# One normalisation pass with a stretch factor, scanned slot numbers and half-precision slot tables in a graph-plus-experts kernel

**Profile.** How to read it: one execution, slowest core, us unless ns; L and a number is a source line. 1 busy time by engine, 2 the same in 40 slices (tenths; PEclk the granted TensorE clock), 3 DMA queues, 4 the chain that set the end, 5 groups by cost and what they waited for, 6 DMA issues and landing times. The chain is left out here.

```text
span 1185.0 us, 20155 instructions
## 1 busy us (share of the span) xinstructions
PE 902.5 (76%) x5615; PEld 603.3 (51%) x5615; DVE 725.4 (61%) x1862; ACT 352.6 (30%) x1036; POOL 568.7 (48%) x560
## 2 busy tenths in 40 slices
PE   5899992676666666676677676564699997999994
PEld 2455541344434434444444344453588776788783
DVE  4697762666656666666555554768466665566662
ACT  3232320001010010101100000650367676576772
POOL 1000002777777777777777775003244444344442
PEclk9999996666666676666566765556899999999997
DMA  6544441444444444444443333730033232233332
GB/s 209 212 163 160 178 168 63 140 141 143 146 138 145 137 145 138 144 145 140 144 125 106 105 105 102 245 105 0 19 51 51 47 49 48 37 51 48 49 49 24
DMA packets 69581, 130.79 MB, mean 110 GB/s; under 512 B 11291, under 2 KB 43827, under 8 KB 69351
## 3 DMA queue, kind: packets, MB, share of 16 engines
q0 software_dynamic: 30672, 69.11, 23.6%
q1 hardware_dynamic: 38102, 60.20, 15.0%
q10 hardware_dynamic: 704, 0.19, 0.1%
HBM read 89.71 MB, written 39.75 MB: 109 GB/s over the span
## 5 line engine op out<-in xcount | busy, mean ns | idle before, releaser
L730 POOL DMA_INDIRECT gathered<-y_table,row_idx x415 | 408.3, 984 | 320.6 <-POOLq L220 194.4
L748 PE MATMUL p_sum<-gathered,hot_w 128*128 128x256 f32 x830 | 369.3, 597 | 185.0 <-DVE hot_w L757 137.6
L748 PEld LDWEIGHTS p_sum<-gathered,hot_w 128*128 128x128 f32 x830 | 220.6, 293 | 333.5 <-DVE hot_w L757 242.5
L769 DVE TENSOR_TENSOR acc<-p_sum,acc 128x256 f32 x415 | 175.9, 424 | 219.5 <-PE p_sum L748 215.4
L1247 PE MATMUL p_h<-xe_h,w1h 128*128 128x128 f16 x896 | 175.9, 221 | 9.7 <-issue 6.6
L1247 PE MATMUL p_h<-xe_h,w1l 128*128 128x128 f16 x896 | 175.9, 221 | 0.0
L1247 PE MATMUL p_h<-xe_l,w1h 128*128 128x128 f16 x896 | 175.8, 221 | 0.0
L1258 PE MATMUL p_y<-w,h_h 128*128 x448 | 172.2, 385 | 2.7 <-DVE h_l L1319 2.7
L1208 ACT ACTIVATE h<-p_h,params 128x128 f32<-128x128 f32 x448 | 127.8, 368 | 97.9 <-PE p_h L1247 97.8
L757 DVE TENSOR_SCALAR hot_w<-iota_row,dst_rel,weight 128x128 f32<-128x128 f32 x415 | 147.1, 356 | 15.7 <-PEq L220 15.7
L330 PE MATMUL p_y<-wgh,xt 128*128 128x512 f16 x400 | 130.6, 389 | 6.4 <-DVE xt L468 3.6
(11 more groups left out here) (228 smaller groups left out, 923.6 us busy)
## 6 DMA issues: line engine op xcount, KB each, us to landing
y_table<-ystage SPq DMA_DIRECT2D x48, 512.0 KB, 2.6
wstage<-in_L_ffn_W SPq DMA_DIRECT2D x64, 256.0 KB, 2.8
gathered<-y_table,row_idx POOLq DMA_INDIRECT x415, 2.8
out<-acc SPq DMA_DIRECT2D x5, 640.0 KB
xn_table<-xn SPq DMA_DIRECT2D x5, 640.0 KB, 3.3
x_in<-in_x SPq DMA_DIRECT2D x4, 640.0 KB, 5.4
wg<-in_L_gnn_W SPq DMA_DIRECT2D x8, 256.0 KB, 6.5
xs<-in_x SPq DMA_DIRECT2D x1, 1280.0 KB
```

The source lines that it names most:

```text
L730: pool.indirect_dma_start(out=gathered[:, p % RING, :], out_offset=None, in_=y_table[:, :], in_offset=bass.IndirectOffsetOnAxis(ap=row_idx ...
L748: pe.matmul(p_sum[p % SUMS][:, 0:D], hot_w[:, p % HOTS, :], gathered[:, p % RING, :], start=True, stop=True).then_inc(summed, 1)
L769: V.tensor_tensor(here, p_sum[p % SUMS][:, 0:D], here, ALU.add).then_inc(added, 1)
```

**Old kernel.**

| | before |
|---|---|
| median of 3 executions (lowest, highest) | 1187.63 us (1187.12, 1189.65) |
| the profiled execution: its time, its span | 1186.74 us, 1185.0 us |
| mean granted TensorE clock | 0.781 |
| busy over the span | PE 76%, DVE 61%, POOL 48%, ACT 30% |
| gathers' last addition to `acc` ends | 736.9 us |
| reads of the first two groups of `x` issued | 737.2 us |
| last group's logits written | 794.7 us |
| first product of the count matrices starts | 801.2 us |
| first gather of expert rows issued | 837.3 us |
| first expert product starts | 842.85 us |
| DVE in one group of five: residual, bn_stats, bn_aggr | 1.48, 1.73, 0.45 us |
| DVE in one unit of the slot loop: tile one-hots, row one-hots, weighted one-hots | 0.44, 0.81, 0.90 us |
| ACT, one tile: square with its sum, copy out of PSUM | 0.41, 0.37 us |
| experts, 864 to 1170 us: PE busy, DVE busy, granted clock | 296.5, 192.1 of 306 us, 0.99 |

**Task.**

```python
x = x + _L0_gnn_ref(_layernorm(x), W, W_root, bias, edge_index, edge_type_8)   # 3125 x 256, ends in relu
x = x + _L0_ffn_ref(_layernorm(x)[None], Wr, br, ln_g, ln_b, W1, b1, W2, b2)[0]

def _L0_ffn_ref(x, ...):                       # 8 experts, hidden 1024, the best 2 of each row
    logits = xt @ Wr + br                      # xt is the once-normalised row
    top_p, top_idx = top_k(softmax(logits), 2)
    weights = top_p / top_p.sum(axis=-1, keepdims=True)
    xn = (xt - mean(xt)) * rsqrt(var(xt) + 1e-5)    # normalised a second time
    xe = xn * ln_g[e] + ln_b[e]
    y = gelu(xe @ W1[e] + b1[e]) @ W2[e] + b2[e]
    out = sum of weights * y over the two experts chosen
```

**Modification.** The second normalisation is folded into the first: the rows are normalised once, with 1/sqrt(v + eps(v + eps)), and the logits, made from these rows, are multiplied by the ratio `stretch` of the two roots. ScalarE writes the rows; the squares and sums over them are gone. The root of the next group is issued among the evictions of the present one. `x` of the first two groups is read at the end of the gathers' block, `b2_rows` in the experts' block. The choice is made in two parts (20 tiles, then 5), in the block of the normalisation. Running sums are tensor_tensor_scan in place of doubling steps and of single additions, rounding is done by adding and subtracting a large constant, the count and slot products take f16, and the gate weights are no longer put through the slot product: they are stored behind each row in `xn_table` (8 more columns), come with the gather, and DVE copies the expert's one out.

```diff
-    xn_table = nc.dram_tensor("xn_table", (NT * P, D), F32).ap()
+    xn_table = nc.dram_tensor("xn_table", (NT * P, D + NX), F32).ap()
...
+                    for g in range(2):
+                        sp.dma_start(x_in[:, g, :, :], row_group(g * TG, TG, x)).then_inc(x_in_loaded[g], 16)
...
-                    load(0)
-                    load(1)
-                    sp.dma_start(b2_rows[:], a["L0_ffn_b2"].partition_broadcast(P)).then_inc(b2_loaded, 16)
...
+                    sp.wait_ge(gate_ready, 1)
+                    sp.dma_start(row_group(0, NT, xn_table)[:, :, D:D + NX], gate[:]).then_inc(gate_stored, 16)
...
                 @block.scalar
                 def _(act):
+                    def normalize(g, t):
+                        nc.scalar.activation(xn[:, g % 2, t, :], acc[:, g * TG + t, :], ACT.Identity,
+                                             bias=shift[:, g % 2, t:t + 1], scale=rstd[:, g % 2, 1, t:t + 1]).then_inc(xn_ready, 1)
+                    def keep(g, t):
+                        n = g * TG + t
+                        act.wait_ge(turned, n + 1)
+                        wait_from_first(act, tile_logit, n - 3)
+                        nc.scalar.activation(xn_t[:, n % 4, :], p_turn[n % 2][:, 0:D], ACT.Copy).then_inc(kept, 1)
+                    root(0)
+                    for g in range(NG):
+                        act.wait_ge(shift_ready, g + 1)
+                        wait_from_first(act, xn_stored[g % 2], 16 * (g // 2))
+                        normalize(g, 0)
+                        for t in range(1, TG):
+                            normalize(g, t)
+                            keep(g, t - 1)
+                            if t == TG - 2 and g + 1 < NG:
+                                root(g + 1)
+                        keep(g, TG - 1)
                     act.wait_ge(gap_ready, 1)
                     nc.scalar.activation(ratio[:], gap[:], ACT.Exp).then_inc(ratio_ready, 1)
+                    for u in range(2 * NG):
+                        act.wait_ge(tile_hots, u + 1)
+                        wait_from_first(act, hots_used, u - 1)
+                        for t in range(TG):
+                            no = u // 2 * TG + t
+                            ins = nc.scalar.activation(slot_hot[:, u % 2, t, 1, :], slot_hot[:, u % 2, t, 0, :], ACT.Copy,
+                                                       scale=tok_c[:, no:no + 1])
+                        ins.then_inc(token_hots, 1)
...
                 @block.vector
                 def _(dve):
+                    def moments(g):
+                        ...
+                        link(dve, V.tensor_scalar(var_eps[:, g % 2, 0, :], mv[:, g % 2, :, 1], EPS, None, ALU.add))
+                        V.scalar_tensor_tensor(var_eps[:, g % 2, 1, :], var_eps[:, g % 2, 0, :], EPS, mv[:, g % 2, :, 1],
+                                               ALU.mult, ALU.add).then_inc(var_ready, 1)
+                    residual(0)
+                    moments(0)
+                    for g in range(NG):
+                        if g + 1 < NG:
+                            residual(g + 1)
+                        roots(g)
+                        if g + 1 < NG:
+                            moments(g + 1)
+                    dve.wait_ge(iotas_ready, 5)
+                    logits_of(0, 0, EARLY_T)
+                    link(dve, choose(0, EARLY_T))
+                    logits_of(1, EARLY_T, NT)
+                    choose(EARLY_T, NT).then_inc(chosen_ready, 1)
+                    ...
+                    link(dve, V.tensor_tensor_scan(scan[:].rearrange("p e t -> p (e t)"), not_first[:].rearrange("p e t -> p (e t)"),
+                                                   p_tot[:, 0:flat], 0.0, ALU.mult, ALU.add))
+                    V.tensor_tensor(place[:], scan[:], p_later[:, 0:flat].rearrange("p (e t) -> p e t", e=NX), ALU.subtract)
+                    link(dve, V.tensor_scalar(rounded[:], scan[:, :, NT - 1], 63.5, 1.0 / P, ALU.add, ALU.mult))
+                    link(dve, V.tensor_scalar(tiles_f[:], rounded[:], BIG, BIG, ALU.add, ALU.subtract))
+                    link(dve, V.tensor_tensor_scan(end_e[:], ones[:, 0:NX], tiles_f[:], 0.0, ALU.mult, ALU.add))
+                    ...
+                    for u in range(2 * NG):
+                        k, tiles = u % 2, slice(u // 2 * TG, (u // 2 + 1) * TG)
+                        wait_from_first(dve, hots_used, u - 1)
+                        V.tensor_tensor(slot_hot[:, k, :, 0, :], iota_slot[:].unsqueeze(1).to_broadcast([P, TG, ST]), ...)
+                        V.tensor_tensor(row_hot[:, k, :, :], iota_row[:].unsqueeze(1).to_broadcast([P, TG, P]), ...)
+                        if u == 0:
+                            ...  # one_more, wk, and gate[:], 128 x 25 x 8
...
@@ the experts' part, apply_ln and weigh
             dve.wait_ge(turned, s + 1)
             wait_from_first(dve, xe_ready, s)
+            V.tensor_copy(gate_now[:, s % 4:s % 4 + 1], rows[:, par, ds(expert + D, 1)]).then_inc(gate_kept, 1)
...
-            V.tensor_scalar(y[:, par, :], y0[:], slot_w[:, ds(s, 1)], None, ALU.mult).then_inc(y_ready, 1)
+            V.tensor_scalar(y[:, par, :], y0[:], gate_now[:, s % 4:s % 4 + 1], None, ALU.mult).then_inc(y_ready, 1)
```

More of the change, by code:

```diff
@@ L682, in build, with row_group @@
         w2 = sb("w2", [P, 2 * NX, HC // 2, 2, D], F16)
+        TG = 5
+        NG = NT // TG
+        assert NT == TG * NG and NG % 2 == 1 and NG >= 3
+        def row_group(t, n, ap):
+            return ap[ds(t * P, n * P), :].rearrange("(t p) d -> p t d", p=P)
+        x_in = sb("x_in", [P, 2, TG, D], F32)
+        x_in_loaded = [sem("x_in_loaded0"), sem("x_in_loaded1")]
         with ExitStack() as s3:
@@ L791, in build, with arr @@
         slot_add = sb("slot_add", [P, ST], F32)
-        slot_w = sb("slot_w", [P, ST], F32)
         tile_expert = sb("tile_expert", [P, ST], I32)
-        b2_rows = sb("b2_rows", [P, NX, D], F32)
         b2_loaded = sem("b2_loaded")
[L796 to L802, removed]
-        with ExitStack() as s4:
[L806 to L817, removed]
+        with ExitStack() as s4:
+            def arr(name, shape, dt=F32):
+                return sb(name, [P] + list(shape), dt, s4)
+            xn = arr("xn", [2, TG, D])
+            xn_t = arr("xn_t", [4, D])
+            stats, mv = arr("stats4", [TG, 6]), arr("mv4", [2, TG, 2])
+            var_eps, std, rstd = (arr(n, [2, 2, TG]) for n in ("var_eps4", "std4", "rstd4"))
+            shift, stretch = arr("shift", [2, TG]), arr("stretch", [NT])
+            iota_e, iota_slot, trash = arr("iota_e", [NX]), arr("iota_slot", [ST]), arr("trash", [1])
+            later_h, ones_h = arr("later_h", [P], F16), arr("ones_h", [P], F16)
+            not_first = arr("not_first", [NX, NT])
+            valid, far, tok_c = (arr(n, [NT]) for n in ("valid", "far", "tok_c"))
+            hot_k = arr("hot_k", [2, NT, NX])
+            top = [arr(f"top{k}", [NT]) for k in range(2)]
+            rest, both, gate = (arr(n, [NT, NX]) for n in ("rest", "both", "gate"))
+            which, gap, ratio, one_more = (arr(n, [NT]) for n in ("which", "gap", "ratio", "one_more"))
+            wk = arr("wk", [2, NT])
+            chosen = arr("chosen", [NX, NT], F16)
+            rounded, tiles_f, end_e, begin_e = (arr(n, [NX]) for n in ("rounded", "tiles_f", "end_e", "begin_e"))
+            where = arr("where", [2, NT])
+            scaled, slot_no, slot_tile, slot_row = (arr(n, [2, NT]) for n in ("scaled", "slot_no", "slot_tile", "slot_row"))
+            expert_f, expert_c = arr("expert_f", [ST]), arr("expert_c", [ST])
+            x_in_f = x_in[:].rearrange("p b t d -> p (b t d)")
+            HALF_N = float(N // 2)
+            assert N // 2 + P < 2048
+            ended = x_in_f[:, 0:ST * NX].rearrange("p (s e) -> p s e", e=NX)
+            FREE, LN = ST * NX, NT * NX
+            lower_than, cand = (x_in_f[:, FREE + n * LN:FREE + (n + 1) * LN].rearrange("p (t e) -> p t e", e=NX) for n in (0, 1))
+            scan, place, place2 = (x_in_f[:, FREE + n * LN:FREE + (n + 1) * LN].rearrange("p (e t) -> p e t", e=NX) for n in (2, 3, 4))
+            place_k = x_in_f[:, FREE + 5 * LN:FREE + 7 * LN].rearrange("p (k t e) -> p k t e", k=2, e=NX)
+            row_hot, slot_hot = arr("row_hot", [2, TG, P], F16), arr("slot_hot", [2, TG, 2, ST], F16)
+            used, token = arr("used", [ST]), arr("token", [ST])
+            unused = arr("unused", [ST])
@@ L854, in _ @@
[L854 to L925, removed]
@@ L927, in _ @@
-                @block.tensor
-                def _(pe):
-                    pe.wait_ge(rows_loaded, 32)
-                    for g in range(NG):
-                        def turn(t):
-                            pe.wait_ge(xr_ready, TG * g + (t + 1))
-                            if t < 2:
-                                wait_from_first(pe, kept, TG * g)
-                            else:
-                                pe.wait_ge(kept, TG * g + (t - 1))
```

(131 more changed lines are left out.)

154 lines of the change are left out of this document (45 added, 109 removed).

**Forecast.** No engine was taken to bound the changed stage; its engines wait in a ring. Gains of about 4.0 (start), 15 (normalisation), 10 (choice, sums) and 5 us (slot loop) make 34, less 1.5 given back: 1155 us, range 1148 to 1164.

**Effect.** Faster: a run takes 2.7% less time than it did.

The changed kernel took 1157.93 us in the median of four executions (1152.63, 1155.80, 1160.06 and 1210.53 us) against 1187.51 us before. The one of 1210.53 us ran at a mean granted clock of 0.709 where the others had 0.777 to 0.786, and the ratio to before, 0.9732 with a 95% interval of 0.9691 to 0.9774, leaves it out. The forecast was 1155 us, 1148 to 1164.

What follows compares the result with a forecast made beforehand.

Steps and rivals of the forecast that it cites:

- The normalisation: Normalisation stage: without the squares, 7 us, five groups of about 5.8 us and a tail; 37.5 us for 52.7, 15 less.
- The wait for x: Start of the stage: DVE, which waited 4.5 us for x, starts about 4.0 us sooner with x read during the gathers.
- the step that failed: Normalisation: PE fed without gaps gets the full clock, as in the slot loop after 4.8 us, halving its 7 us a group.
- the case that came: Normalisation: PE stays at clock 0.50, the stage loses some 8 us of the gain, 1163 us; no separate chance given.
- 1.4 us a tile: Normalisation: PE needs about 1.4 us a tile, 7 us a group, at clock 0.50, and half of that at full clock.
- a ring that closed once per group: Normalisation before: ACT, PE and DVE wait for one another once per group, 9.2 us; no engine busy over 38 of 53 us.
- Choice and sums: Last logits to slot loop, 18.9 us before: 20 tiles' choice hides; 3.3, 1 and 4.4 us remain, 10 less.
- Slot loop: Slot loop to read_now: DVE unit 1.9 to about 1.3 us, gate 1.9 and expert table 1.7 added; 22.8 to 17.5 us.
- Experts: Expert part: unchanged, as PE is its limit and one DVE copy per slot fits in DVE's idle time.
- 1.5 us given back for gaps and contention: Whole kernel: 1.5 us taken off the 34 us of summed gains, for gaps and DMA contention, with no stage named.
- The forecast's strongest way to end slower: Experts: copy from the gathered row delays xe, PE waits 0.7 us in 56 slots, 39 us, 1194 us; slower 0.03 overall.
- The sum: Whole kernel: stage gains sum to 34 us, 1.5 us given back, 1155 us predicted; chance of faster 0.96.

**Why the prediction was right, and where it was not.**

The main cause of the measured gain (ratio 0.973, 30 to 32 us) is that one stage, in which nothing else runs, became shorter in all its parts: from the first residual to the first read of the slot table it took 94.5 us before and 65.7 us after. The normalisation gave 13.2 us, the choice 2.6, the sums 7.0, the slot loop 5.9, and the wait for `x` ahead of it another 3.9. With the normalisation and the early `x` alone the kernel took 1170.9 us, which is about half of the gain, and every later stage up to the experts was as long as before to 0.3 us. The last addition of the gathers came 3.1 us later than before and the first expert product 1.1 to 1.4 us later after the stage, so that less of the 32.6 us reached the end: 26.7 us between the two profiled executions, 30 to 32 us between the medians.

- **The wait for x.** Forecast 4.0 us less; it was 3.9 us. With the first reads put back at the head of the stage it was 4.94 us again from the last addition to the first residual and the kernel took 1159.9 us, against 1156.7 us for the change.
- **The normalisation.** Forecast: 37.5 us where 52.7 had gone, because PE, fed without gaps, would get the full clock within a few us, as it had in the slot loop before. This is the step that failed. PE was fed with gaps of no more than 0.5 us, 9.69 of 10 us busy between 770 and 780 us, and the granted clock was 0.50 from 744 us to the end of the stage. The group of five tiles took 6.34 us where 5.8 were expected, PE's 1.17 us a tile and a gap of 0.5 us at the seam. The stage came out at 39.4 us, so the step was mis-sized by 1.9 us only, because DVE is nearly as slow: with half of the logit products left out, DVE was the limit, with 5.32 us a group, and the slot loop began 3.8 us sooner. As an estimate from this run, 3.8 us is also about the most that a faster PE could have given here. For the case that came, the clock staying at 0.50, the forecast had named some 8 us of loss and 1163 us; the loss was 1.9 us and the times 1157.9 and 1156.7. The reason lies in its 1.4 us a tile for PE at half clock, a sum of busy times of weight loads: by that price five groups take 35 us, and with the 7 us ahead of them and the tail the stage would have been 43.5 us. Loads and products overlap, and a tile took 1.17 us from start to start.
- **Why the pass is so much shorter.** The forecast read the pass before as a ring that closed once per group, and the trace of before bears it out (lines below): the root waited, by way of DVE's sums, for the last square of the group in front, the first row of the next group was written 2.4 us behind the root, and from root to root it took 9.19 us. In the change the period is 6.34 us, for the squares with their sums are gone (0.60 us a tile on ScalarE from start to start), and so is DVE's own pass over the rows (1.70 us a group). How the 13.2 us divide among these was not run apart. The place of the new root matters too: with the root of the next group issued behind the last eviction instead of among them, PE stood still 1.86 us between groups and the stage took 45.7 us, 6.3 us more. That is what the early place protects, and not a share of the 13.2 us: in the kernel before, the root stood ahead of three evictions, but behind the squares.
- **Choice and sums.** Forecast 8.7 us for 18.9; it was 9.3. The choice for 20 tiles did hide behind PE. The missing 0.6 us lie in the choice of the last five tiles, 4.1 us for 3.3, while products and sums took 5.2 us for 5.4. DVE reached the last five 0.5 us late, because the f16 `chosen` of the first 20 tiles (160 elements) took 0.87 us where its neighbours took 0.32 to 0.33. It is written in another order than memory's, and one of the sums' instructions reads so, 400 elements of place times one-hot, 1.00 us where the same count took 0.57 before. That the order is the cause was not run apart; f16 as such is not, for 640 row one-hots took 0.81 us in f32 before and 0.82 us in f16.
- **Slot loop.** Forecast 17.5 us; it was 16.9. The forecast gave the reason as DVE's dropped third one-hot (a unit of 1.9 us falling to 1.3; measured 1.92 and 1.25). That is only a part: with the slot product in f32 and nothing else changed the loop took 21.4 us, 4.5 of the 5.9 us gone, as PE at half clock set the pace of the first units and the longer product held up the two buffers behind them. The size was nearly right and the reason incomplete: without the half-precision product most of DVE's shorter work would have been lost.
- **Experts.** Forecast: unchanged, with 1.5 us given back for gaps and contention somewhere. From the first read of the slot table to the first expert product it took 1.1 to 1.4 us longer. The part behind that was 342.2 us before and 340.7 to 343.9 us in the kernels after, with the same work in each, and one DVE copy per slot cost nothing that can be seen. The forecast's strongest way to end slower, that this copy would make PE wait 0.7 us in each of 56 slots, did not come: slots follow one another 5.56 to 5.57 us apart (median) in both.
- **Gathers.** Not in the forecast: in the trace after, the last addition came 3.1 us later than before. It isn't the early reads of `x`, for with them put back it came at 740.5 us as well. Whether the change has a hand in it stays open, as there is only one trace of the kernel before.
- **The sum.** That the total came out near 1155 us is in part luck. The normalisation fell 1.9 us short and choice and sums 0.6, the slot loop gave 0.6 more, and the 1.5 us given back without a place happened to cover the 1.1 to 1.4 us ahead of the experts.

The ring of the pass before, around one root (the last square of a group, the first of DVE's sums, the root, the first row of the next group):

```profile
771.19 0.42 ACT L922 ACTIVATE dst_rel<-xr 128x256 f32<-128x256 f32 x1
...
771.73 0.17 DVE L874 TENSOR_SCALAR mean<-total 128x5 f32<-128x5 f32 x1 [0.70 <-ACT dst_rel L922]
...
772.54 0.21 ACT L909 ACTIVATE std<-var_eps 128x10 f32<-128x10 f32 x1 [0.84 <-DVE var_eps L877]
...
774.93 0.59 ACT L917 ACTIVATE xr<-acc,shift,rstd 128x256 f32<-128x256 f32 x1
```

Where the 1.1 to 1.4 us ahead of the first expert product went can be read, but was not tested apart. Before and after, the first gather of rows and the first transpose of them:

```profile
837.29 0.97 POOL L1156 DMA_INDIRECT rows<-xn_table,read_now  x1 [3.88 <-ACT read_now L1189]
...
840.17 0.29 PEld L1234 LDWEIGHTS p_x<-ident,rows 128*128 128x128 f32 x2 [5.14 <-DMA rows<-xn_table,read_now]
```

```profile
806.73 0.35 SPq L1157 DMA_DIRECT2D b_rows<-in_L_ffn_b  x1
...
807.76 0.97 POOL L1167 DMA_INDIRECT rows<-xn_table,read_now  x1 [66.68 <-SPq L1154]
...
811.58 0.29 PEld L1245 LDWEIGHTS p_x<-ident,rows 128*128 128x128 f32 x2 [6.73 <-DMA rows<-xn_table,read_now]
812.42 0.15 DVE L1303 COPY gate_now<-rows 128x1 f32 x1 [5.95 <-PE p_x L1245]
```

The gather takes 3.8 us to PE instead of 2.9 us. It runs beside the 1 MB read of `b2_rows` (the line named `b_rows`), which the change had moved to just there; and DVE's copy of the gate, 0.15 us, stands ahead of the scaling. The kernel that had only the new normalisation and the early `x`, with the old place of this read, the shorter rows and no copy, needed 6.43 us for the whole step; all kernels with the rest of the change 7.45 to 8.13 us. The longer rows are a less likely cause than the read: over all 56 gathers of expert rows the median from issue to landing is 2.8 us before and after.

**What to carry to other kernels.**

Where a stage runs by itself, look for the instruction that closes its ring, and ask where in its engine's order it stands: a 0.2 us root put three places further back cost 6.3 us. In a loop over two buffers two units can't take less than the steps of one unit added up (here 0.45, 1.27 and 1.37 us, measured 3.2 for two), however short the longest step is; after shortening one engine's step, price this ring again before taking the credit. And don't count on a faster TensorE clock because another stage got one: price the stage at both clocks, from start to start where loads and products overlap, and see which engine comes next.

**What the runs showed of the hardware.**

TensorE's clock did not rise in the normalisation although PE was busy for 9.4 to 9.7 of 10 us with f32 transposes and products of 8 columns; it stayed at 1.2 GHz (0.50) in every kernel here, also with half of the logit products. In the slot loop it stayed at 0.50 with f16 products (PE busy 6.47 of 15.37 us) and rose to 2.4 GHz in the kernel that differed by f32 products there (PE busy 3.64 of 4.00 us before it rose). In the experts it rose to 2.4 GHz 3 to 5 us behind the first product. There it could fall again: the first and the second trace of the changed kernel, windows from the first expert product on,

```profile
814.40:817.40 3.00, 3.00 (x27) 2.94 (x28) 0.88 (x3) 0.20 (x1) 0.95 (x1) 0.50 0.00 0
817.40:820.40 3.00, 1.90 (x26) 1.72 (x23) 0.00 (x0) 2.71 (x7) 0.00 (x0) 0.86 0.22 51
820.40:823.40 3.00, 2.17 (x15) 1.44 (x16) 1.81 (x3) 2.30 (x8) 0.00 (x0) 0.71 0.00 0
823.40:826.40 3.00, 3.00 (x27) 2.43 (x26) 0.88 (x3) 0.49 (x2) 0.95 (x1) 0.72 0.17 45
```

```profile
814.50:817.50 3.00, 2.95 (x26) 2.89 (x27) 0.88 (x3) 0.20 (x1) 0.95 (x1) 0.50 0.02 5
817.50:820.50 3.00, 2.23 (x27) 2.05 (x24) 0.00 (x0) 2.65 (x7) 0.00 (x0) 0.75 0.18 45
820.50:823.50 3.00, 2.11 (x24) 1.65 (x25) 1.79 (x4) 2.35 (x8) 0.00 (x0) 1.00 0.00 0
823.50:826.50 3.00, 3.00 (x39) 2.35 (x37) 1.32 (x6) 1.96 (x6) 0.95 (x1) 1.00 0.15 45
```

show the same program once with the clock back at half for some 3 us and once without: the second and third slots took 8.05 and 6.18 us in the one and 7.16 and 5.50 in the other, 1.6 us of the 3.15 us by which the two differ behind the first expert product.

An indirect gather's issue on POOL takes 0.95 us, but more than 1.02 and up to 1.5 us in about one case of ten, 37 to 46 of 415 in each trace. A timeline of the change shows one with its neighbour on DVE, the write of a half-precision weight part:

```profile
603.15 0.95 POOL L743 DMA_INDIRECT gathered<-y_table,row_idx  x1 [0.30 <-issue]
...
604.15 0.69 DVE L786 SCALAR_TENSOR_TENSOR w<-wstage,w 128x512 f16<-128x512 f32 x1
604.40 1.26 POOL L743 DMA_INDIRECT gathered<-y_table,row_idx  x1 [0.30 <-PE p_sum L761]
```

In this trace 41 of the 43 slow issues overlap such a write, and 31 of the 372 others. The slow issues add 12.0 to 15.3 us to the gathers from trace to trace, 12.5 before and 14.7 in the change's first trace, whose last gather was issued 2.6 us later. They don't explain where the gathers end: with the root put late the last gather was issued 4.6 us later than before with 1.0 us more in slow issues, and with the slot product in f32 1.7 us later with 0.4 us less. The Trainium skill (GPSIMD Engine Reference, Key points) says that GpSimd shares its SBUF interfaces with VectorE and names contention with DVE instructions with two SBUF inputs; this write is one of them, and the trace agrees in time and place, but no run here took the writes away. That all seven other traces have the last addition 2.2 to 5.1 us later than the one before stays unexplained.

A copy of 56 elements with a scale from memory took ScalarE 0.328 us alone, and five in a row 1.27 us, so 0.235 us each behind the first. The Trainium skill (ScalarE: Activation LUTs, What ACT_TABLE_LOAD costs) gives 186 ns, 93 ns more for each operand that is a pointer, 0.833 ns an element and an overlap of 93 ns. An estimate from these figures is 326 ns for the first and 233 ns for each behind it, and the trace agrees.

The scan over 200 elements took 0.570 us, where elementwise work on 200 took 0.36 to 0.37 us; one scan replaced five doubling steps of 0.40 to 0.47 us each.
